# A routed expert stage in pairs of 64-slot blocks instead of single blocks of 128 slots

## What was changed

A block has 64 slots, and two blocks, which may belong to different experts, are worked on together as a pair: 26 blocks in 13 pairs. The first block's results come from columns 0 to 63 of the array, the second's from columns 64 to 127. W1 of both experts is loaded for each pair, its bias as row 192 of it, in rows 0 to 127 and 128 to 207; there are two buffers of such a pair's weights. The second block's W2 is copied by GpSimd inside SBUF to a tile of its own, two pairs ahead. The two blocks of a pair are added to two different accumulators in DRAM, which are read back and added at the end. The token loads are issued by ScalarE instead of SyncE. The copy of the pair's rows follows 5 steps of the recurrence instead of 4.

```diff
-    NB = (2 * N - E) // P + E
+    HP = P // 2
+    NHB = (2 * N - E) // HP + E
+    NB = -(-NHB // 2)
-    NW = 3
+    NW = 2
+    PAD = w1.shape[1] - P
...
@@ SyncE
             def load_w1(b):
                 w = b % NW
-                e = nc.sync.value_load(ebi[0:1, b:b + 1], min_val=0, max_val=E - 1)
+                es = [nc.sync.value_load(ebi[0:1, 2 * b + k:2 * b + k + 1], min_val=0, max_val=E - 1) for k in range(2)]
                 if b >= NW:
-                    sp.wait_ge(s_h1, 2 * (b - NW + 1))
-                sp.dma_start(W1[0:H, w, :, :], w1[bass.DynSlice(e, 1)].rearrange("e p (a f) -> p (e a) f", a=2)).then_inc(s_w1[w], 16)
-                sp.dma_start(W1[H:H + 1, w, 1, :], b1[bass.DynSlice(e, 1)]).then_inc(s_w1[w], 16)
+                    sp.wait_ge(s_h1, 4 * (b - NW + 1))
+                for k in range(2):
+                    rows_of = w1[bass.DynSlice(es[k], 1)].rearrange("e d f -> (e d) f")
+                    sp.dma_start(W1[:, w, k, 0, :], rows_of[0:P]).then_inc(s_w1[w], 16)
+                    sp.dma_start(W1[0:PAD, w, k, 1, :], rows_of[P:P + PAD]).then_inc(s_w1[w], 16)
...
-            load_w1(0)
-            sp.wait_ge(s_brow, 1)
-            sp.wait_ge(s_sct, 16 * 2 * T)
-            load_tokens(0)
-            load_tokens(1)
-            load_w1(1)
-            load_tokens(2)
-            load_w1(2)
-            for b in range(3, NB):
-                load_tokens(b)
+            for b in range(NB):
                 load_w1(b)
-            sp.wait_ge(s_add, 16 * LAST[0])
-            sp.dma_start(acc[:, 0:T - 1, :], sums[1:1 + P * (T - 1), :].rearrange("(t p) n -> p t n", p=P)).then_inc(s_sld, 16)
-            sp.dma_start(acc[0:ROWS[T - 1], T - 1, :], sums[1 + P * (T - 1):1 + N, :]).then_inc(s_sld, 16)
+            for k, into in enumerate((acc, acc2)):
+                sp.wait_ge(s_add, 16 * LAST[0])
+                sp.dma_start(into[:, 0:T - 1, :], sums[k][1:1 + P * (T - 1), :].rearrange("(t p) n -> p t n", p=P)).then_inc(s_sld, 16)
+                sp.dma_start(into[0:ROWS[T - 1], T - 1, :], sums[k][1 + P * (T - 1):1 + N, :]).then_inc(s_sld, 16)
...
@@ GpSimd
+            def copy_w2(b):
+                e = nc.gpsimd.value_load(ebi[0:1, 2 * b + 1:2 * b + 2], min_val=0, max_val=E - 1)
+                if b >= 2:
+                    pool.wait_ge(s_y, 2 * (b - 1))
+                pool.tensor_copy(W2B[:, b % 2, :, :], W2[:, bass.DynSlice(e, 1), :, :].rearrange("p e m n -> p (e m) n")).then_inc(s_w2b, 1)
             def add_blocks(b0, b1_):
                 for b in range(b0, b1_):
+                    pool.wait_ge(s_row, 2 * (b // 4 + 1))
+                    pool.wait_ge(s_yc, b + 1)
                     if b:
                         pool.wait_ge(s_add, 16 * b)
-                    pool.wait_ge(s_row, 2 * (b // 4 + 1))
-                    pool.wait_ge(s_yc, b + 1)
-                    pool.indirect_dma_start(out=sums, out_offset=bass.IndirectOffsetOnAxis(ap=slot_row[:, b:b + 1], axis=0),
+                    pool.indirect_dma_start(out=sums_of, out_offset=bass.IndirectOffsetOnAxis(ap=slot_row[:, b:b + 1], axis=0),
                                             in_=ysb[:, b % 3, :], in_offset=None, compute_op=ALU.add).then_inc(s_add, 16)
+                    if b + 2 < NB:
+                        copy_w2(b + 2)
...
@@ ScalarE
-            for b in range(NB):
-                act.wait_ge(s_bt, b + 1)
-                act.wait_ge(s_set, filled("XT"))
-                act.activation(XT[0:H, b % 2, :, :], ps[0:H, 6 + b % 2, 0:256].rearrange("p (a m) -> p a m", a=2), ACT.Copy).then_inc(s_btc, 1)
+            def load_tokens(b):
+                if b >= 4:
+                    act.wait_ge(s_xg[b % 4], 32 * (b // 4))
+                for k in range(2):
+                    r = nc.scalar.value_load(row_i[0:1, 2 * b + k:2 * b + k + 1], min_val=0, max_val=2 * T * E)
+                    act.dma_start(xg[HP * k:HP * k + HP, b, :], xs_halves[bass.DynSlice(r, 1)].rearrange("b p n -> p (b n)")).then_inc(s_xg[b % 4], 16)
+            def copy_rows(b):
+                act.wait_ge(s_bt, 2 * b + 2)
+                act.activation(XT[:, b % 2, :, :], ps[:, 6, 0:2 * P].rearrange("p (a m) -> p a m", a=2), ACT.Copy).then_inc(s_btc, 1)
+            def gelu(b):
                 for n in range(2):
                     if n == 0 and b >= 2:
-                        act.wait_ge(s_y, b - 1)
-                    act.wait_ge(s_h1, 2 * b + n + 1)
+                        act.wait_ge(s_y, 2 * (b - 1))
+                    act.wait_ge(s_h1, 4 * b + 2 * n + 2)
                     act.activation(hT[:, b % 2, 3 * n:3 * n + 3, :], ps[:, 2 * (b % 2) + n, 0:3 * P].rearrange("p (f m) -> p f m", f=3),
                                    ACT.Gelu_apprx_tanh).then_inc(s_ge, 1)
+            act.wait_ge(s_brow, 1)
+            act.wait_ge(s_sct, 16 * 2 * T)
+            load_tokens(0)
+            load_tokens(1)
+            copy_rows(0)
+            load_tokens(2)
+            for b in range(NB):
+                if b:
+                    copy_rows(b)
+                gelu(b)
+                if b + 3 < NB:
+                    load_tokens(b + 3)
...
@@ VectorE
-                if n % 4 == 3:
-                    copy_block(n // 4)
+                if n % 5 == 4:
+                    copy_block(n // 5)
...
+            dve.tensor_tensor(acc[:, 0:T - 1, :], acc[:, 0:T - 1, :], acc2[:, 0:T - 1, :], ALU.add).then_inc(s_sld, 1)
...
@@ TensorE
             def spread(b):
-                pe.wait_ge(s_xg[b % 4], 16 * (b // 4 + 1))
-                if b >= 2:
-                    pe.wait_ge(s_btc, b - 1)
-                for m in range(2):
-                    ins = pe.transpose(ps[0:H, 6 + b % 2, P * m:P * m + P], xg[:, b, H * m:H * m + H], ident)
-                ins.then_inc(s_bt, 1)
+                pe.wait_ge(s_xg[b % 4], 32 * (b // 4 + 1))
+                pe.wait_ge(s_btc, b)
+                for k in range(2):
+                    pe.matmul(ps[HP * k:HP * k + HP, 6, 0:P], xg[:, b, HP * k:HP * k + HP], ident, start=True, stop=True)
+                pe.matmul(ps[0:HP, 6, P:2 * P], xg[:, b, P:D], ident, start=True, stop=True).then_inc(s_bt, 1)
+                pe.matmul(ps[HP:P, 6, P:2 * P], first[:, :], ident, start=True, stop=True).then_inc(s_bt, 1)
             def hidden(b):
...
                 for f in range(FM):
-                    o = ps[:, 2 * (b % 2) + f // 3, P * (f % 3):P * (f % 3) + P]
-                    pe.matmul(o, W1[:, w, 0, P * f:P * f + P], XT[:, b % 2, 0, :], start=True, stop=False)
-                    ins = pe.matmul(o, W1[:, w, 1, P * f:P * f + P], XT[:, b % 2, 1, :], start=False, stop=True)
-                    if f % 3 == 2:
-                        ins.then_inc(s_h1, 1)
+                    for k in range(2):
+                        for m in range(2):
+                            for c in range(2):
+                                at = P * f + HP * c
+                                ins = pe.matmul(ps[HP * c:HP * c + HP, 2 * (b % 2) + f // 3, P * (f % 3) + HP * k:P * (f % 3) + HP * k + HP],
+                                                W1[:, w, k, m, at:at + HP], XT[:, b % 2, m, HP * k:HP * k + HP], start=(m == 0), stop=(m == 1))
+                                if f % 3 == 2 and k == 1 and m == 1:
+                                    ins.then_inc(s_h1, 1)
             def outputs(b):
...
+                pe.wait_ge(s_w2b, b + 1)
...
-                    ins = pe.matmul(o, hT[:, b % 2, f, :], W2[:, bass.DynSlice(e, 1), f, :].rearrange("p e n -> p (e n)"), start=(f == 0), stop=(f == FM - 1))
-                ins.then_inc(s_y, 1)
+                    one = pe.matmul(ps[0:HP, 4 + b % 2, 0:D], hT[:, b % 2, f, 0:HP], W2[:, bass.DynSlice(e, 1), f, :].rearrange("p e n -> p (e n)"),
+                                    start=(f == 0), stop=(f == FM - 1))
+                    two = pe.matmul(ps[HP:P, 4 + b % 2, 0:D], hT[:, b % 2, f, HP:P], W2B[:, b % 2, f, :], start=(f == 0), stop=(f == FM - 1))
+                one.then_inc(s_y, 1)
+                two.then_inc(s_y, 1)
...
+            turn_shares()
             pe.wait_ge(s_eb, 1)
             pe.wait_ge(s_w2, 64)
             spread(0)
             for b in range(NB):
                 if b + 1 < NB:
                     spread(b + 1)
                 hidden(b)
-                if b == 0:
-                    turn_shares()
```

More of the change, by code:

```diff
@@ L14, with vit_block @@
 P = 128
[L17 to L22, removed]
+CONSTS = (("ident", 128), ("headmask", 6), ("vmask", 192), ("iota", 8), ("blocks_from", 10), ("through", 64),
+          ("block", 26), ("no_token", 5), ("before", 128), ("alternate", 37),
+          ("region", 8), ("token", 5), ("dummy", 1), ("column", 128), ("half_rows", 1))
+def vit_block(nc, patches, places, weights_in, biases_in, memory, w1, w2, b2, out_w, out_b, bk_scale, consts, out):
     B, S, D = out.shape
@@ L137, in vit_block @@
         cend = sb("cend", [P, E])
[L138 to L141, removed]
+        cmpb = sb("cmpb", [1, NHB, E])
```

(78 more changed lines are left out.)

49 lines of the change are left out of this document (26 added, 23 removed).

## What the kernel has to compute

```python
logits = x @ gate_w + gate_b                       # x: 592 x 192, 8 experts
probs = softmax(logits)
topv, topi = top_k(probs, 2)
topv = topv / sum(topv)
comb = sum(topv[..., None] * one_hot(topi, 8))
h = gelu(einsum('bnd,edf->bnef', x, w1) + b1)      # w1: 8 x 192 x 768
y = einsum('bnef,efd->bned', h, w2) + b2           # w2: 8 x 768 x 192
ffn_out = einsum('bne,bned->bnd', comb, y)
G = bk_green_diag(a)                               # a recurrence of 37 steps, both ways
spec_out = clip([G.real, G.imag]) @ out_w + out_b
return ffn_out + bk_scale * spec_out               # added to the residual
```

## Where the time went without the edit

| what | value |
|---|---|
| median of three runs | 231.45 us |
| the profiled execution | 227.1 us, its span 225.3 us |
| TensorE matmul, busy | 200.4 us (89%) |
| VectorE, busy | 114.2 us (51%) |
| ScalarE, busy | 82.3 us (37%) |
| GpSimd, busy | 82.7 us (37%) |
| TensorE matmul, 145 to 210 us | 65.0 of 65.0 us |
| mean DMA share and rate, 145 to 210 us | 0.69, 148 GB/s |
| highest DMA rate in a slice (start of the kernel) | 391 GB/s |
| chain that ended last | TensorE 69%, VectorE 8%, DMA 7%, ScalarE 7% |

### Profiler output for the unedited kernel

How to read it: one execution, slowest core, us unless ns; L and a number is a source line. 1 busy time by engine, 2 the same in 40 slices (tenths; PEclk the granted TensorE clock), 3 DMA queues, 4 the chain that set the end, 5 groups by cost and what they waited for, 6 DMA issues and landing times.

```text
span 225.3 us, 4771 instructions
## 1 busy us (share of the span) xinstructions
PE 200.4 (89%) x1571; PEld 172.4 (77%) x1571; DVE 114.2 (51%) x464; ACT 82.3 (37%) x277; POOL 82.7 (37%) x107
## 2 busy tenths in 40 slices
PE   7996979889898989977656789999999999999993
PEld 5894758568686866857542278999999999999982
DVE  5007658453362756664657405677877735100053
ACT  2006766866747368562120033222323222323100
POOL 8913003435435448545154300223432232424300
PEclk9999999999999999998875879999999999999999
DMA  6999999992000000001011568677767877761142
GB/s 178 373 242 217 189 189 148 312 391 96 0 17 4 0 21 19 18 20 35 22 46 35 145 181 218 154 181 173 172 144 152 166 173 184 166 136 18 20 98 81
DMA packets 16543, 28.92 MB, mean 128 GB/s; under 512 B 1581, under 2 KB 13071, under 8 KB 16008
## 3 DMA queue, kind: packets, MB, share of 16 engines
q1 hardware_dynamic: 13752, 26.21, 45.1%
q0 software_dynamic: 2768, 2.41, 7.5%
HBM read 21.13 MB, written 7.47 MB: 127 GB/s over the span
## 4 chain that ended last, share of the span: by engine, by line
PE 69%; DVE 8%; DMA 7%; ACT 7%; SPq 3%; issue 3%; POOL 1%; ACTq 0%; POOLq 0%; DVEq 0%
PE ps L1259 15%; PE ps L1246 11%; PE ps L1247 10%; DMA wsb<-in_biases 5%; PE ps L1145 5%; ACT Eb L627 4%; PE ps L1128 3%; PE ps L1066 3%; PE ps L1083 3%; PE ps L1071 2%; PE ps L1084 2%; PE ps L1097 2%; PE ps L1037 2%; PE ps L1038 2%; PE ps L1235 2%
## 5 line engine op out<-in xcount | busy, mean ns | idle before, releaser
L567 POOL DMA_INDIRECT sums<-mid,slot_row x15 | 23.6, 1574 | 60.7 <-DVE mid L933 47.7
L1246 PE MATMUL ps<-XT,early 128*128 128x128 f32 x204 | 40.5, 281 | 0.2 <-ACT XT L704 0.2
L1247 PE MATMUL ps<-XT,early 128*128 128x128 f32 x204 | 40.4, 281 | 0.0
L710 ACT ACTIVATE mid<-ps 128x384 f32<-128x384 f32 x34 | 16.7, 492 | 59.4 <-PE ps L1247 59.4
L1259 PE MATMUL ps<-early,mid 128*128 x204 | 36.0, 326 | 0.0
L528 POOL TENSOR_TENSOR Eb<-Eb,rs 128x400 f32<-128x400 f32 (+2 forms) x23 | 20.2, 881 | 40.2 <-DVE rs L802 40.0
L1259 PEld LDWEIGHTS ps<-early,mid 128*128 128x128 f32 x204 | 32.8, 190 | 0.0
L1246 PEld LDWEIGHTS ps<-XT,early 128*128 128x128 f32 x204 | 31.8, 196 | 0.4 <-issue 0.4
L1247 PEld LDWEIGHTS ps<-XT,early 128*128 128x128 f32 x204 | 31.9, 198 | 0.0
L775 DVE TENSOR_REDUCE mx<-ps 128x4 f32<-128x400 f32 (+2 forms) x23 | 13.4, 583 | 21.1 <-PE ps L1066 12.3
L627 ACT ACTIVATE Eb<-ps,mx 128x100 f32<-128x100 f32 (+1 forms) x60 | 19.8, 348 | 9.7 <-DVE mx L775 9.7
(11 more groups left out here) (199 smaller groups left out, 362.9 us busy)
## 6 DMA issues: line engine op xcount, KB each, us to landing
early<-in_w SPq DMA_DIRECT2D x17, 576.0 KB
early<-in_w SPq DMA_DIRECT2D x4, 1152.0 KB, 15.9
slots_in<-zero SPq DMA_DIRECT2D x1, 3977.0 KB, 34.6
pT<-in_patches SPq DMA_DIRECT2D x6, 392.0 KB, 7.0
mid<-slots_in SPq DMA_DIRECT2D x17, 97.0 KB, 3.5
wsb<-in_weights SPq DMA_DIRECT2D x1, 720.0 KB
wsb<-in_weights SPq DMA_DIRECT2D x1, 438.8 KB
sums<-h SPq DMA_DIRECT2D x4, 96.0 KB, 1.8
```

The source lines that it names most:

```text
L567: pool.indirect_dma_start(out=sums, out_offset=bass.IndirectOffsetOnAxis(ap=slot_row[:, b:b + 1], axis=0), in_=ysb[:, b % 3, :], in_offset ...
L710: act.activation(hT[:, b % 2, 3 * n:3 * n + 3, :], ps[:, 2 * (b % 2) + n, 0:3 * P].rearrange("p (f m) -> p f m", f=3), ACT.Gelu_apprx_tanh ...
L1246: pe.matmul(o, W1[:, w, 0, P * f:P * f + P], XT[:, b % 2, 0, :], start=True, stop=False)
L1247: ins = pe.matmul(o, W1[:, w, 1, P * f:P * f + P], XT[:, b % 2, 1, :], start=False, stop=True)
```

## A guess before measuring

TensorE was taken to bound the stage: -19 us for four units fewer, +13 for ScalarE's loop, +1.5 at the start, -4.5 in sum, and 0.5 or so gained by turning shares early; 226 us, range 216 to 237.

## Measured

The edit cost 6.0% of the run time.

The kernel takes 242.15 us (median of four runs, 241.46 to 242.71) against 230.5 us before (four runs, 227.14 to 232.74). The ratio is 1.060, 95% interval 1.049 to 1.071: it is slower. The profiled execution took 241.74 us, its span 239.8 us.

What follows compares the result with a forecast made beforehand.

Steps and rivals of the forecast that it cites:

- -19 + 13 = -6 us: Stage: 19 us freed on TensorE by four units fewer, 13 us lost to ScalarE's loop over ten pairs.
- Four rounds fewer: TensorE in the stage: a pair costs some 4.9 us, about like a block, so four units fewer free 19 us.
- 96 passes of 64 moving columns take about 2.6 us: A pair's hidden matmuls on TensorE: 2.6 us, like the 24 full passes before; outputs again 1.95 us.
- ScalarE's loop: Loads 2.3, row copy 0.5, turning 0.45, hidden matmuls 2.6, semaphore 0.3: near 6.2 us for ten pairs, 13 us lost.
- The start: Start of the stage: 1.5 us lost because four token loads are issued ahead of the first row copy.
- The last pairs: End of the stage: pairs at TensorE's some 4.9 us; weights landing late with two buffers only named as a risk.
- GpSimd's copies and VectorE: Stage: GpSimd's copies and additions fit into 6 us; VectorE's recurrence needs 5.2 us per pair and is covered.
- this traffic: Hidden weights in the stage: 1.28 MB per pair, 206 GB/s, which the start of the kernel exceeds.
- The warning in the prediction: ScalarE's loads take 1.7 us each or weights land late: pairs every 7.3 us, 237 us; slower by over 2% 0.23.

Runs made afterwards that it cites:

- the last kernel: Against the changed kernel: ScalarE's loads behind the row copy, second pair's W1 behind its tokens, half the W1 traffic, no W2 copies after the second pair; 226.78 us, ratio 0.982.

## Looking back

### Why the prediction was wrong

The prediction was 226 us, faster; the kernel takes 242.15 us, 6.0% slower than before (interval 4.9 to 7.1%).

**The main cause.** The change removes four of seventeen rounds on TensorE, and the loss inside the remaining thirteen takes all of it back: from the first to the last hidden matmuls seventeen blocks took 78.0 us and thirteen pairs take 78.4 us. The first holder is ScalarE, which between the last GELU of a pair and the row copy that releases the next hidden matmuls reads two row numbers and issues two token loads (2.15 us in a round of the trace). With these loads moved behind the row copy, and nothing else changed, the pairs came every 6.02 us instead of 6.51 and the ratio to the kernel before fell from 1.060 to 1.040. It did not fall further because other loops of almost the same length stand behind it (below). What then makes the kernel slower rather than equal is, most of all, the start of the stage: 15.7 us from the known experts to the first hidden matmuls, where it had been 7.4 us.

**The sum beside the traces.** The prediction put the stage itself at -19 + 13 = -6 us, its start at +1.5 and everything else at nothing but half a microsecond. Between the two profiled executions the stage is 0.4 us longer, its start 8.3, the part ahead of it 4.7 and the end 1.1. So two terms failed by 6 to 7 us each: the cost of the start, and the time of the thirteen pairs, which came 6.4 to 6.7 us apart in the middle and not 6.2, and 7.8 us apart at the first two and 6.4 at the last two, where 4.9 was taken.

**Four rounds fewer: mis-sized.** The prediction gave a pair 4.9 us on TensorE, like a block, and counted 4 x 4.85 = 19 us. With ScalarE's loads moved, the start eased (the second pair's W1 asked for only after its tokens), and half of the weight traffic and GpSimd's copies of W2 taken away, the chain of waits held TensorE alone and a pair took 5.57 us. So the gain open to the change was 17 x 4.85 - 13 x 5.57 = 10.0 us. What failed in this term was "96 passes of 64 moving columns take about 2.6 us": from the start of the hidden matmuls to that of the outputs it is 3.1 us (172.68 to 175.80), about 32 ns for a pass where 27 were taken, from rows in which 128 and more columns were moved. Why a pass does not get shorter than that is open. Even without every loop in its way the kernel was only 1.8% faster than before (226.78 us, ratio 0.982).

**ScalarE's loop: right in kind, 0.3 us short.** It was forecast at 6.2 us per pair from two loads issued by SyncE 1.15 us apart; the pairs come every 6.51 us. The forecast left out the last GELU (0.49 us), which stands in the loop too, and had the hidden matmuls at 2.6 us instead of 3.0. The two loads held up the row copy by 2.0 us in the mean of ten pairs where 2.3 were taken, and the copy and the wait behind it cost 0.3 us less. On ScalarE a load costs 0.28 us for reading the row number, 0.15 us for the address and 0.49 us for the issue, about 1.2 us in all. Leaving out GpSimd's copies or half of the weights did not move this distance (6.46 and 6.52 us); moving the loads did.

The Trainium skill, page "DMA: Bandwidth & Descriptors", section "Issuing engines are not separate DMA queues", says that starting DMAs from several engines saves only the sequencer's time for starting them, which is usually small against the DMA. In this case's trace the time is small against the DMA too, 1.2 us beside 5.9 us from issue to landing (median of the token loads). But from the third pair on nothing waited for the landing, while the issue of two loads held up the row copy by 2.0 us in the loop that set the pace.

**The start: right in kind, five times too small.** The prediction added 1.5 us for four token loads ahead of the first row copy; the trace has 8.3 us. It had counted the issue of the loads and not what is asked for beside them: SyncE asks for 2.56 MB of W1 from 130.4 us on, the tokens of the second pair, asked for by 136.3 us, land at 143.3, and TensorE turns both pairs' tokens before its first hidden matmul. Up to 150 us the token loads took 6.6 to 7.5 us to land, and 1.8 to 3.8 us in the kernel before. With the second pair's W1 asked for only after its tokens had landed, the 15.7 us became 12.4; with half of the W1 traffic, 12.6. With both, and ScalarE's loads moved, 10.1 us were left (126.08 to 136.22), still 2.7 us over the kernel before. In that rest lie the four loads issued one after the other (4.2 us); they were not tried by themselves.

**The last pairs.** The prediction had them at TensorE's pace. With two buffers, the last pair's W1 is asked for when the hidden matmuls two pairs back end (213.8 us) and lands at 222.0; TensorE waited, and the last two hidden starts are 6.4 us apart:

```profile
222.69 1.50 PE L1294 MATMUL ps<-xn,early 128*64 128x64 f32 x44 [1.13 <-DMA early<-in_w]
```

With half of the traffic they were 5.1 us apart. The end behind the last hidden matmuls is 1.1 us longer.

**The part ahead of the stage: not foreseen, and not shown to come from the change.** The experts were known at 128.56 us instead of 123.82. Some 2 us of it arose between 23.9 and 27.4 us, where the granted clock of TensorE fell and the same matmuls started 0.99 us apart instead of 0.50. That is its lower level, 1.2 GHz. Another 2.4 us arose from 102.5 to 119.3 us, at a mean granted clock of 0.70; the kernel before did the same from 100.4 to 114.8 us, at 0.88. The other kernels of this document, which have the same front part as the changed one, had the experts at 124.3 to 129.5 us, and the earliest, the one with only ScalarE's loads moved, is within 0.5 us of the kernel before. So at most about that is put down to the change itself; what makes the clock fall was not found.

**GpSimd's copies and VectorE: half right.** The prediction gave the recurrence 5.2 us per pair; it takes 6.7, because each copy of W2 holds VectorE for about 1.5 us. That is not what paces this kernel: with the copies left out alone, the pairs still came every 6.46 us. (The ratio to the kernel before fell to 1.038 all the same, from 1.060; most of that could not be found in its trace.) But it is one of two loops that stand behind ScalarE's. With the loads moved and the start eased the kernel took 236.18 us (ratio 1.030); with the copies also gone 234.0 (1.013); with half of the W1 traffic gone instead 231.24 (1.011); with both gone 226.78 (0.982). The steps from 1.030 to 1.013 and to 1.011 are at the edge of what their intervals tell apart, the one to 0.982 is clear. Neither alone frees TensorE. The other of the two is the DMA: with the loads moved and the start eased, at 1.28 MB of weights per pair, the DMA share was 0.94 between 150 and 205 us, and the additions, each waiting for the last, took up to 7.0 us to land. The prediction had let this traffic through because the start of the kernel moves more (391 GB/s). It did not ask how busy the DMA engines were: in the stage 228 GB/s took a share of 0.88. And it had GpSimd's copies and additions fit into 6 us; with only ScalarE's loads moved, the additions came 5.7 to 7.4 us apart up to the ninth, and mostly waited for the last one to land.

**The warning in the prediction.** It named pairs every 7.3 us, through slow loads or late weights, and 237 us. The time lies beyond it; but for the first two, the pairs were never that slow, and the missing part is the start and the front.

### What to carry to other kernels

When the bottleneck engine gets fewer rounds, write down the length of every loop through which one round releases the next, on each engine, not only the one being shortened; here TensorE's 5.6, ScalarE's 6.5, VectorE's 6.7 with some slack, and the chain of additions, whose landings took up to 7.0 us, all lay within a microsecond and a half, so that one repair showed only the next. DMA issues with register reads belong where their engine would wait anyway, not between two dependent operations. And a small load lands late when much is asked for ahead of it or beside it: in a stage's first round, small data that everything waits for must go ahead of large data for the round after (here that was worth 3.3 us).

### What the runs showed of the hardware

A GpSimd copy and a VectorE operation with two inputs in SBUF do not run together. In one round of the changed kernel's trace the copy runs from 173.36 to 175.09 and the square of two numbers (L988), started at 173.47, ends with it: 1.64 us instead of 0.15. Over the recurrence it is this line that is held, seven times:

```profile
L988 DVE TENSOR_TENSOR dsq<-dre x33: 137/148/1870, 158.0 to 200.4; 32x2 f32<-32x2 f32 x33
```

(The columns are smallest, median and largest duration in ns, then first and last start.) Operations with one tile input and scalars, on one number per row, ran beside the copy at their usual length. The kernel with ScalarE's loads moved shows it, where the copy happened to start a little earlier in a step:

```profile
171.35 1.73 POOL L567 COPY xr<-early 128x1152 f32 x1
171.42 0.19 DVE L994 TENSOR_SCALAR dre<-dre,dri 32x1 f32<-32x1 f32 x1
171.65 1.46 DVE L990 TENSOR_TENSOR dsq<-dre 32x2 f32<-32x2 f32 x1
```

One input alone does not make an operation safe, though: near the end of the same trace a subtraction with one input of 128x2 numbers (L1016) started 0.42 us into a GpSimd copy and took 1.33 us, until the copy's end, where it took 0.16 us in the last kernel, which has no copy there.

The Trainium skill, page "SBUF — State Buffer", section "SBUF: two separate sides", states this: the two engines share a pair of ports under an exclusive lock, which a VectorE operation with two SBUF inputs needs against a GpSimd operation that reads SBUF, and the loser is blocked wholly. The trace agrees, with 1.64 us beside 0.15.

An addition of 128 rows into DRAM took 3.6 us to land at a DMA share of 0.72, 4.4 us at 0.88 and 5.2 us (up to 7.0) at 0.94, medians of the whole stage beside the shares from 150 to 205 us, in the kernel before, in the changed one, and in the one with the loads moved and the start eased. With half of the weights taken from the last (share 0.57) it was 3.6 us.
